# The first-row counts of a group moved as 34 rows instead of 32, with a mask place more behind each 16 slots

**Profiler page.** The page is one execution under the profiler, slowest core; times in us unless marked ns, Lnnn a source line. Parts: engine busy times, 40 slices in busy tenths (PEclk is TensorE's granted clock), DMA queues, the critical chain, the costliest instruction groups (busy, mean ns, idle before and its releaser), DMA issues.

```text
span 725.5 us, 10446 instructions
## 1 busy us (share of the span) xinstructions
PE 623.6 (86%) x3402; PEld 241.0 (33%) x3467; DVE 392.0 (54%) x736; ACT 552.9 (76%) x614; POOL 58.6 (8%) x126
## 2 busy tenths in 40 slices
PE   2746999898888998898888988889988998989994
PEld 2611333243333433243333433334332433334332
DVE  0875454556546564556554664555555565546612
ACT  0234999778788887778788887788877787888994
POOL 5050000001000010001000010000100010000100
PEclk9998999999999999999999999999999999999997
DMA  8999999999999999999999999999999999999300
GB/s 247 422 407 419 413 409 407 409 407 416 409 414 411 430 409 415 407 408 416 407 420 418 408 396 408 411 408 408 376 418 412 387 398 384 409 428 373 130 17 15
DMA packets 21030, 274.03 MB, mean 378 GB/s; under 512 B 3377, under 2 KB 3441, under 8 KB 4497
## 3 DMA queue, kind: packets, MB, share of 16 engines
q1 hardware_dynamic: 18896, 269.79, 91.5%
q0 software_dynamic: 2032, 2.93, 1.2%
q10 hardware_dynamic: 80, 1.05, 0.7%
HBM read 270.57 MB, written 2.10 MB: 376 GB/s over the span
## 4 chain that ended last, share of the span: by engine, by line
DMA 68%; PE 11%; DVE 11%; issue 6%; POOL 1%; ACT 1%; SPq 1%; DVEq 1%; POOLq 0%
DMA adj_ring<-in_adj_blocks 66%; DVE masks L409 7%; PE count L605 4%; PE acc L613 4%; DMA left_half<-support 2%; PE totals L579 1%; DVE left_wts L456 1%; POOL left_support L311 1%; DVE support L449 1%; DVE sums L463 1%; SPq L210 0%; DVEq L512 0%; DVE halves L486 0%; ACT wts L384 0%; PE acc L629 0%
## 5 line engine op out<-in xcount | busy, mean ns | idle before, releaser
L384 ACT ACTIVATE wts<-count 128x1024 uint16<-128x1024 f32 x512 | 498.9, 1023 | 109.9 <-PE count L605 109.9
L409 DVE TENSOR_SCALAR masks<-adj_ring 128x1024 bf16<-128x1024 f32 x512 | 325.0, 687 | 272.9 <-DMA adj_ring<-in_adj_blocks 233.1
L605 PE MATMUL count<-masks,within 128*128 128x512 bf16 x986 | 302.4, 386 | 14.8 <-DMA masks<-carries_sb 8.1
L613 PE MATMUL acc<-wts,support 128*128 128x512 bf16 x998 | 302.5, 382 | 7.4 <-ACT sums L365 5.5
L613 PEld LDWEIGHTS acc<-wts,support 128*128 128x128 f16 x1024 | 100.6, 98 | 133.0 <-ACT sums L365 11.0
L579 PE MATMUL totals<-masks,one_row 128*32 128x512 bf16 x1024 | 103.5, 400 | 47.4 <-DVE masks L409 47.4
L605 PEld LDWEIGHTS count<-masks,within 128*128 128x128 bf16 x1024 | 78.2, 99 | 130.3 <-issue 61.7
L579 PEld LDWEIGHTS totals<-masks,one_row 128*32 128x32 bf16 x1024 | 26.2, 94 | 151.2 <-DVE masks L409 104.0
L300 POOL DMA_DIRECT2D masks<-carries_sb x34 | 20.9, 615 | 543.6 <-ACT carries_sb L356 543.6
L456 DVE TENSOR_SCALAR left_wts<-carries 64x512 uint16<-64x512 f32 x34 | 23.6, 694 | 17.6 <-PE carries L596 16.7
L352 ACT ACTIVATE totals_sb<-totals 128x512 bf16<-128x512 f32 x34 | 20.3, 597 | 8.3 <-PE totals L579 7.7
(11 more groups left out here) (76 smaller groups left out, 137.1 us busy)
## 6 DMA issues: line engine op xcount, KB each, us to landing
adj_ring<-in_adj_blocks SPq DMA_DIRECT2D x128, 2048.0 KB, 18.1
out<-result POOLq DMA_DIRECT2D x7, 256.0 KB, 7.9
x_cols<-in_x_columns ACTq DMA_DIRECT2D x1, 1024.0 KB, 8.1
x_cols<-in_x_columns SPq DMA_DIRECT2D x1, 1024.0 KB, 11.8
masks<-carries_sb POOLq DMA_DIRECT2D x30, 32.0 KB, 6.5
out<-result SPq DMA_DIRECT2D x1, 256.0 KB, 2.0
left_support<-support POOLq DMA_DIRECT2D x8, 4.0 KB, 7.6
left_half<-support POOLq DMA_DIRECT2D x4, 2.0 KB, 11.2
```

The costliest lines, as they stand in the source:

```text
L384: act.activation(wts[i % WTS][:, :].bitcast(u16), count[i % 2][:, :], ACT.Relu, scale=128.0).then_inc(wts_ready, 1)
L409: dve.tensor_scalar(masks[:, slot(i, last), :], adj_ring[i // LOAD % RING][:, i % LOAD, :], 0.0, None, ALU.not_equal).then_inc(mask_ready, 1)
L605: add = mm(count[i % 2][:, rows], within[:, :], mask_of(i, c, last), start=True, stop=True, skip_group_check=True)
L613: add = mm(acc[c][:, :], support[:, BLOCKS - 1 - i, :, :].rearrange("p s d -> p (s d)"), wts[i % WTS][:, c * RUN:(c + 1) * RUN], start=i = ...
```

**Starting point.**

| what | before |
|---|---|
| time, median of 3 | 727.62 us (726.85 to 729.18) |
| profiled execution, its span | 727.23 us, 725.5 us |
| TensorE, ScalarE, VectorE busy | 86%, 76%, 54% |
| DMA over the span | 274.03 MB, mean 378 GB/s |
| DMA share from 72 to 100 us, 100 to 190 us, 660 to 680 us | 1.01, 1.01, 0.83 |
| chain of work that ended last | loads of `adj_ring` 66%, TensorE 11%, VectorE 11% |
| TensorE waiting for the first `left_half` (once) | 5.5 us |

**Task.**

```python
support = x @ weight
mask = (adj != 0)
rank = jnp.cumsum(mask, axis=1)
deg = rank[:, -1:]
k = jnp.minimum(deg, 100.0)
pos = rank - (deg - k)
w = mask * jnp.where(pos > 0, 0.5 ** (k - pos), 0.0)
y = x + w @ support + bias
return (y - mean(y)) / sqrt(var(y) + 1e-5)   # over the 64 features
```

**Change tried.** A group of 16 is moved with two more rows (34 x 1 KB), which land in a place added behind each 16 slots; no block reads it. The mask buffer has 34 places. A block of the last slab uses the slot it would have in groups of 16, so that each block's slot was last used 32 blocks before. The loads of `left_half`, which only groups of 8 need, have a semaphore of their own.

```diff
@@ -84,7 +84,7 @@
             return ctx.enter_context(nc.semaphore(name))
 
         adj_ring = [sb(f"adj_ring{r}", [P, LOAD, ROWS], fp32) for r in range(RING)]
-        masks = sb("masks", [P, SLOTS, ROWS], bf16)
+        masks = sb("masks", [P, SLOTS + SLOTS // G, ROWS], bf16)
         wts = [sb(f"wts{i}", [P, ROWS], bf16) for i in range(WTS)]
         left_wts = sb("left_wts", [P, RUN], bf16)
         x_cols = sb("x_cols", [P, N // 2], fp32)
@@ -142,24 +142,12 @@
             bank = sup_kept[s][:, :] if s < KEPT else prep_bank[s]
             return bank.rearrange("p (t d) -> p t d", d=D)
 
-        def group_at(i, last):
-            for b, size in groups_of(last):
-                if b <= i < b + size:
-                    return b, size
-
-        def slot(i, last):
-            b, size = group_at(i, last)
-            return (b + size - 1 - (i - b)) % SLOTS
-
-        def slot_user_before(i, last):
-
-            here = slot(i, last)
-            for e in range(i - 1, i - 1 - BLOCKS, -1):
-                if (slot(e, last) if e >= 0 else slot(e + BLOCKS, False)) == here:
-                    return e
-
-        def mask_of(i, c, last):
-            return masks[:, slot(i, last), c * RUN:(c + 1) * RUN]
+        def slot(i):
+
+            return (i // G * (G + 1) + G - 1 - i % G) % (SLOTS + SLOTS // G)
+
+        def mask_of(i, c):
+            return masks[:, slot(i), c * RUN:(c + 1) * RUN]
 
         ones_made = sem("ones_made")
         const_steps = sem("const_steps")
@@ -178,6 +166,7 @@
         sup_upper = sem("sup_upper")
         sup_lower = sem("sup_lower")
         left_loaded = sem("left_loaded")
+        half_loaded = sem("half_loaded")
         adj_loaded = [sem(f"adj_loaded{r}") for r in range(RING)]
         mask_ready = sem("mask_ready")
         totaled = sem("totaled")
@@ -296,9 +285,11 @@
             def move_carries(number, b, size):
 
                 pool.wait_ge(carries_copied, number + 1)
-                first = b % SLOTS
-                pool.dma_start(masks[0:1, first:first + size, :].rearrange("a s (c r) -> a (s c) r", c=CHAINS),
-                               carries_sb[number % 2][CHAINS * (G - size):CHAINS * G, :])\
+
+                first, rows = slot(b + size - 1), CHAINS * (G - size)
+                places = size + 1 if size == G else size
+                pool.dma_start(masks[0:1, first:first + places, :].rearrange("a s (c r) -> a (s c) r", c=CHAINS),
+                               carries_sb[number % 2][rows:rows + CHAINS * places, :])\
                     .then_inc(carry_in[number % 2], 16)
 
             def load_left_support():
@@ -314,7 +305,7 @@
                     for c in range(CHAINS):
                         rows = slice((2 + c) * QUAD + G // 2, (2 + c) * QUAD + G)
                         pool.dma_start(left_half[rows, n, :, :], support[0:1, n * G:n * G + G // 2, :, :])\
-                            .then_inc(left_loaded, 16)
+                            .then_inc(half_loaded, 16)
 
             def invert(slab):
                 pool.wait_ge(norm_steps, slab * NORM_STEPS + VAR_STEP)
@@ -406,7 +397,7 @@
         @block.vector
         def _(dve):
             def compare(i, last=False):
-                dve.tensor_scalar(masks[:, slot(i, last), :], adj_ring[i // LOAD % RING][:, i % LOAD, :], 0.0, None,
+                dve.tensor_scalar(masks[:, slot(i), :], adj_ring[i // LOAD % RING][:, i % LOAD, :], 0.0, None,
                                   ALU.not_equal).then_inc(mask_ready, 1)
 
             def compare_first(loads):
@@ -509,7 +500,7 @@
                         dve.wait_ge(adj_loaded[i // LOAD % RING], loaded + (i // LOAD // RING + 1) * 16)
 
                     if not first or i >= SLOTS:
-                        dve.wait_ge(counted, done + (slot_user_before(i, last) + 1))
+                        dve.wait_ge(counted, done + (i - SLOTS + 1))
                     if not first and i in NORM_AFTER:
                         norm_waits(slab - 1, NORM_AFTER[i])
                     compare(i, last)
@@ -577,7 +568,7 @@
                     for c in range(CHAINS):
                         q = (2 * h + c) * QUAD
                         add = mm(totals[q:q + QUAD, :], one_row[:, QUAD - 1 - j:2 * QUAD - 1 - j],
-                                 mask_of(b + 2 * j + h, c, last), start=j == 0, stop=j == size // 2 - 1,
+                                 mask_of(b + 2 * j + h, c), start=j == 0, stop=j == size // 2 - 1,
                                  skip_group_check=True)
                 if j == size // 2 - 1:
                     add.then_inc(totaled, 1)
@@ -602,7 +593,7 @@
                         pe.wait_ge(carry_in[g % 2], carried_in + (g // 2 + 1) * 16)
                 for c in range(CHAINS):
                     rows = slice(c * RUN, (c + 1) * RUN)
-                    add = mm(count[i % 2][:, rows], within[:, :], mask_of(i, c, last), start=True, stop=True,
+                    add = mm(count[i % 2][:, rows], within[:, :], mask_of(i, c), start=True, stop=True,
                              skip_group_check=True)
                 add.then_inc(counted, 1)
 
@@ -619,7 +610,9 @@
             def add_left(number, b, size):
 
                 pe.wait_ge(left_ready, number + 1)
-                pe.wait_ge(left_loaded, 16 * CHAINS * (GROUPS + GROUPS // 2))
+                pe.wait_ge(left_loaded, 16 * CHAINS * GROUPS)
+                if size < G:
+                    pe.wait_ge(half_loaded, 16 * CHAINS * (GROUPS // 2))
                 for c in range(CHAINS):
                     rows = slice((2 + c) * QUAD, (3 + c) * QUAD)
                     if (b + size) % G == 0:
```

**Estimate beforehand.** The prediction took the adjacency load stream to bound the kernel until the last slab. It counted 16.5 us saved on carry moves, less 2 us for longer waits: 727.6 - 14.5 = 713 us, range 703 to 733.

**After the run.** Run time stayed within half a per cent, up by 0.39%.

The changed kernel takes 730.24 us (median of 9 runs, 730.01 to 731.65) against 727.6 us before (9 runs): ratio 1.0039, 95% interval 1.003 to 1.0047. It is 2.6 us slower; 713 us was forecast.

A forecast was written before the change was run, and what follows sets the result against it.

The forecast's parts named there:

- loads bound the kernel, and only gains before the last slab count: Adjacency loads set the time until about 639 us; load gains before then shorten the run, last-slab slot changes do not.
- The freed semaphore: First group's leftovers start earlier, freeing a 5.5 us TensorE wait while the DMA engines are full; counted as nothing.
- a move holds up all engines because its rows go into one partition: During each carry move, all DMA engines seem held while 32 rows are written into one partition.
- 0.65 us a move: Stream time lost per carry move, from dips to 350 and 317 GB/s; 29 moves before 639 us, 19 us at most.
- I assume that they go to two and the other fourteen keep streaming: In each carry move, 34 rows cannot be dealt evenly to 16 engines, so two carry them and fourteen keep loading.
- seven eighths of the hold, 16.5 us: Share of the 19 us lost to carry moves before 639 us that the change was counted to save.
- The 2 us that the prediction set against it: Taken off the 16.5 us gain for longer waits for the carries.
- rule of the largest divisor: Engine count is the largest divisor up to 16 of the slowest dimension: 16 for 32 rows, 2 for 34.
- its way to the other side: Rows queue on few engines, moves land late, TensorE loses 0.6 us more in 29 groups: about 745 us; slower 0.23.

**Why the prediction was wrong.**

**The main cause.** The change makes each move of first-row counts larger without making it any less in the way: 34 KB instead of 32 KB now go at one time into one partition, and while they are written the adjacency loads, which set the time until the last slab, are held up for longer on all 16 DMA engines. The kernel became 2.6 us slower, 730.24 us against 727.6 us. With 32 rows moved instead of 34 and the rest of the change kept, the kernel took 728.26 us instead of 730.24 us: the two rows cost 1.98 of the 2.64 us. Moving the same 34 KB as 32 wider rows, evenly dealt to 16 engines, took 731.46 us, so the loss doesn't need the uneven deal (the wider rows also start at other places, which no run takes apart). Moving the 34 rows into 34 partitions took 700.81 us (spare buffer) and 701.43 us (mask buffer), so what holds up the loads is the one target partition. The remaining 0.6 us, if it is real, belongs to the slots or the semaphore and was not resolved.

**What was right: loads bound the kernel, and only gains before the last slab count.** From the point where TensorE takes over from the loads to the end it is 85.7 us before and after, and the 2.7 us of the span were all lost ahead of it. The new slots of the last slab did nothing visible. The freed semaphore did start the first group's leftovers earlier (TensorE's wait there fell from 5.5 to 0.9 us), and no run shows that it bought time, as forecast.

**What was right: a move holds up all engines because its rows go into one partition.** The stretch behind a move runs at 285 to 350 GB/s with one target partition and at 394 to 416 GB/s with 34. By the trace's record of each packet, a load packet usually takes 0.61 us; beside a move into one partition some 15 load packets take over 0.95 us, before the change and after it, and beside a move into 34 partitions none or one does (means of 29 moves: 14.6, 15.3 and 0.1). The size was too small: 0.65 us a move, read off two dips, 19 us in all. Against the move into 34 partitions, 32 rows cost 27.5 us, or 0.92 us for each of 30 moves, and 34 rows 29.4 us, or 0.98 us. (The DMA share behind the two moves was 1.03 and 1.00, and not 1.01 to 1.03; nothing rests on it.)

**The step that failed: "I assume that they go to two and the other fourteen keep streaming".** For this the prediction took seven eighths of the hold, 16.5 us, off the time. Both halves of the step are wrong. That 34 rows, unlike 32, cannot be dealt evenly to 16 engines is true; but on GpSimd's queue they went to twelve engines, three rows on eleven and one on the last: 150 fewer packets of 2 to 8 KB over 30 moves, and 30 more of 1 KB. And an engine without rows doesn't keep streaming. Beside the move issued at 251.34 us in the kernel after, 16 load packets at a time take 0.89 to 1.83 us, though four of the engines have no row. With the moves issued from ScalarE's queue two engines do carry the rows, and where these went at once (34 rows from 342.54 to 343.97 us), the fourteen load packets then in flight on the others took 0.93 to 1.73 us, and the stretch ran at 274 GB/s, the next at 437 GB/s. The term of 16.5 us thus became none, however the rows are dealt, and what stayed was two more rows in each move. The 2 us that the prediction set against it, for longer waits for the counts, were none either: TensorE waited 8.1 us for them before and 7.7 us after.

The prediction took its support from the Trainium skill, "DMA: Bandwidth & Descriptors", section "Why a DMA increments its semaphore by 16 and not by 1", by its rule of the largest divisor. The same section has an exception, that GpSimd's queue gives some direct copies 16 engines with the rows divided by 16 and rounded up on each. The packets here agree with the exception: 34 / 16 rounded up is 3, and the move has packets of 3 KB. They agree with the rule on ScalarE's queue, where a move has 34 packets of 1 KB and two endings.

**Where two engines did spare the loads, the kernel lost more elsewhere.** With the moves issued from ScalarE's queue, the rows of nine of the 30 moves were spread over some 10 us between load packets, and there the stream kept 418 to 437 GB/s. But these moves landed after 15.1 to 15.9 us instead of 6.7 us, TensorE waited for the counts (73.6 us in all, up to 16.7 us at once), and the kernel took 764.1 us. The prediction had named this as its way to the other side, rows that queue on few engines and land after TensorE needs them, at about 745 us; it came about on a queue that the change does not use. Part of the 764.1 us is ScalarE's own, since it now waits and issues: the profile's chain gives 2% to its queue.

**What to carry to other kernels.**

A small copy that gathers many partitions into one can cost a saturated load stream much more than its bytes: here 34 KB, 0.08 us at the stream's rate, cost 0.98 us a move more than when it went into 34 partitions. To put such a copy on fewer engines doesn't help by itself: two engines that wrote the rows at once held up the loads of the other fourteen, and two that wrote them slowly were late. Whether a row count deals a copy to two engines or to twelve depends on the queue; read it off the packet sizes before building on it. When a dip in the rate is to be removed, first measure the kernel with the copy aimed elsewhere: that one run gives the most that can be won.

**What the runs showed of the hardware.**

- The hold is not proportional to the rows. Against 34 target partitions (701.4 us measured together with the 16 rows, 700.8 us together with the 32 rows), 16 rows cost 6.7 us over 30 moves (0.22 us each), 32 rows 27.5 us (0.92 us each) and 34 rows 29.4 us (0.98 us each). From 16 to 32 rows that is 20.8 / 16 = 1.3 us a row over the 30 moves, in the first 16 only 0.42 us a row. The two added rows, 1.98 us, lie near the steeper slope (2.6 us). Beside a move of 16 rows one load packet takes over 0.95 us, beside one of 32 or 34 rows some 15.
- The Trainium skill, "SBUF — State Buffer", section "Door 1: The DMA port swizzle", says that DMA bandwidth depends on how many of 16 ports the partitions reach, and "DMA: Bandwidth & Descriptors", section "Where 436 GB/s comes from", gives such a port 256 bits at 850 MHz. By these pages 34,816 B through one port would be 1.28 us, an estimate, and the 18,432 B between 16 and 34 rows 0.68 us; the runs show 0.98 us and 0.98 - 0.22 = 0.76 us a move. No run here shows the ports themselves, and why the first 16 rows are cheap stays open.
- With the moves issued from ScalarE's queue, TensorE, VectorE and ScalarE stood still from 213 to 216 us, waiting for a late move. TensorE's granted clock was 0.64 of full speed in this stretch and 0.50, its lower level of 1.2 GHz, from 216 to 222 us; two `count` matmuls took 1.01 us at 217.87 us and 0.54 us at 200.31 us. So a late move costs more than its wait.
